# Query and key heads kept in their strips of partitions, in fp32, instead of split rows fetched from device memory

**Trace summary.** How to read it: one execution, slowest core, us unless ns; L and a number is a source line. 1 busy time by engine, 2 the same in 40 slices (tenths; PEclk the granted TensorE clock), 3 DMA queues, 4 the chain that set the end, 5 groups by cost and what they waited for, 6 DMA issues and landing times.

```text
span 1052.6 us, 17989 instructions
## 1 busy us (share of the span) xinstructions
PE 837.5 (80%) x4780; PEld 539.3 (51%) x4780; DVE 730.2 (69%) x2127; ACT 653.0 (62%) x1158; POOL 127.0 (12%) x316
## 2 busy tenths in 40 slices
PE   2468777888699878988788877898689888887956
PEld 0355445555365545645456544565356455565535
DVE  1266555796577858687487966688586875868774
ACT  3356555676575747766576756767477766765643
POOL 5101000130001201111011301012011110101000
PEclk9779988999899989999899998999899998999988
DMA  6798999999999999999899998999999999999910
GB/s 124 263 345 300 331 318 331 332 329 351 309 325 331 318 332 300 329 333 344 296 322 341 330 341 300 325 318 336 311 306 329 337 333 320 323 328 347 332 46 21
DMA packets 74694, 320.68 MB, mean 305 GB/s; under 512 B 15728, under 2 KB 17392, under 8 KB 41840
## 3 DMA queue, kind: packets, MB, share of 16 engines
q1 hardware_dynamic: 71632, 319.15, 91.6%
q10 hardware_dynamic: 2976, 0.66, 0.3%
HBM read 165.88 MB, written 149.68 MB: 300 GB/s over the span
## 4 chain that ended last, share of the span: by engine, by line
DMA 36%; PE 29%; SPq 10%; DVE 10%; issue 8%; ACT 4%; ACTq 1%; DVEq 0%; POOL 0%
DMA q_rows<-q_split 18%; DMA raw<-raw 14%; PE pv_ps L1147 8%; PE act_ps L1129 7%; PE act_ps L1101 6%; PE ac_ps L1113 4%; SPq L366 4%; DVE score L801 3%; DVE score L811 3%; SPq L443 2%; DMA q_split<-split 2%; ACT raw L609 2%; DMA score<-raw 2%; SPq L379 2%; PE aux_ps L1010 1%
## 5 line engine op out<-in xcount | busy, mean ns | idle before, releaser
L617 ACT ACTIVATE prob_t<-act_ps 128x512 f32<-128x512 f32 x512 | 287.9, 606 | 177.1 <-PE act_ps L1129 170.3
L811 DVE TENSOR_SCALAR score<-score,row_max 128x512 f32<-128x512 f32 x512 | 245.4, 500 | 206.7 <-PE ac_ps L1113 141.7
L609 ACT ACTIVATE raw<-act_ps 128x512 f32<-128x512 f32 x512 | 271.3, 607 | 182.4 <-PE act_ps L1101 177.8
L1129 PE MATMUL act_ps<-ident,score 128*128 128x128 f32 x2048 | 315.6, 290 | 71.2 <-DVE score L811 58.8
L1129 PEld LDWEIGHTS act_ps<-ident,score 128*128 128x128 f32 x2048 | 255.4, 149 | 183.6 <-issue 102.5
L801 DVE CUSTOM_DVE_ANT_0 score<-ac_ps,score 128x512 f32<-128x512 f32 x512 | 340.8, 684 | 10.1 <-DMA score<-raw 10.1
L1113 PE MATMUL ac_ps<-k_rows,q_rows 128*128 128x512 f32 x512 | 244.4, 505 | 22.4 <-DVE row_max L801 21.7
L1101 PE MATMUL act_ps<-pos_rows,q_rows 128*128 128x512 f32 x512 | 175.6, 448 | 87.0 <-DMA q_rows<-q_split 86.9
L1101 PEld LDWEIGHTS act_ps<-pos_rows,q_rows 128*128 128x128 f32 x512 | 94.5, 203 | 178.5 <-issue 91.1
L1147 PE MATMUL pv_ps<-prob_t,v_cols 128*32 128x512 f32 x1024 | 144.6, 640 | 0.8 <-ACT prob_t L617 0.8
L1113 PEld LDWEIGHTS ac_ps<-k_rows,q_rows 128*128 128x128 f32 x512 | 98.7, 203 | 55.1 <-DVE row_max L801 42.4
(11 more groups left out here) (108 smaller groups left out, 505.5 us busy)
## 6 DMA issues: line engine op xcount, KB each, us to landing
raw<-raw SPq DMA_DIRECT2D x128, 1026.0 KB, 7.2
score<-raw SPq DMA_DIRECT2D x128, 1024.0 KB, 9.5
q_rows<-q_split SPq DMA_DIRECT2D x128, 128.0 KB, 8.4
q_split<-split SPq DMA_DIRECT2D x32, 256.0 KB, 5.3
k_rows<-k_split SPq DMA_DIRECT2D x256, 32.0 KB, 7.5
k_split<-split SPq DMA_DIRECT2D x16, 256.0 KB, 8.3
x_prep<-L_attn_x SPq DMA_DIRECT2D x8, 256.0 KB, 5.4
o_sum<-heads_out SPq DMA_DIRECT2D x128, 16.0 KB
```

Of the source, the lines that this page charges most:

```text
L609: nc.scalar.activation(raw[:, k % 2, it, 1:ROW], act_ps[it][:], ACT.Copy).then_inc(raw_copied, 1)
L617: nc.scalar.activation(prob_t[:, prob_slot((k - LAG_EXP) % H), jt, :], act_ps[jt][:], ACT.Exp, scale=SCALE).then_inc(exp_done, 1)
L811: nc.vector.tensor_scalar(s, s, row_max[:, c:c + 1], None, ALU.subtract).then_inc(shifted_max, 1)
L1129: last = nc.tensor.transpose(act_ps[jt][:, it * P:(it + 1) * P], score[:, slot, it, jt * P:(jt + 1) * P], ident[:])
```

**Starting point.**

| quantity | value |
|---|---|
| three timed runs | 1059.3, 1056.34, 1054.87 us |
| the profiled execution | 1054.35 us, span of the records 1052.6 us |
| TensorE busy | 837.5 us (80%) |
| VectorE busy | 730.2 us (69%) |
| ScalarE busy | 653.0 us (62%) |
| GpSimd busy | 127.0 us (12%) |
| DMA queue of SyncE | 319.15 MB, 91.6% of 16 engines' span |
| mean granted TensorE clock | 0.929 |

**Task.**

```python
xn = layernorm(layernorm(x)) * gamma + beta
q, k, val = (xn @ Wq + bq), (xn @ Wk + bk), (xn @ Wv + bv)     # 16 heads of 8
p = (pe @ Wpos)                                                # 512 positions, 16 heads of 8
AC = einsum('bihd,bjhd->bhij', q + u, k)
BD = relative_shift(einsum('bihd,jhd->bhij', q + v, p))        # rows of 512 re-cut out of rows of 513
out = softmax((AC + BD) / sqrt(128)) @ val                     # per head
x = x + out @ Wf + bf
x = x + layernorm(gelu(layernorm(x) @ ternary(W_fc).T)) @ ternary(W_proj).T
```

**Modification.** Queries stay in the partitions where the projection puts them, in two copies (with u and with v). Head h has the partitions 8h to 8h+7; four heads share a strip of 32. Keys and encodings are kept in four copies, each of which holds one head of every strip and zeros for the others, so that a product over the 32 partitions of a strip is the product of one head. Both score products are plain fp32 and use a row strip of TensorE; the heads are taken in an order in which neighbouring steps lie in different strips, and content and position products are issued in turn. Position scores use two PSUM banks and transposed scores the other two, where both shared four. The heads' results gather in one PSUM bank over two groups, and two pairs of products with 0/1 matrices bring heads and sums into place. SyncE's stores and loads of queries, keys, encodings and heads go.

```diff
 BANK_USES = [(1, "start", "tern", "gamma"), (4, "start", "tern", "fc_t"), (5, "start", "tern", "proj_t"),
              (1, "start", "vals", "v"), (3, "start", "tail", "h0"), (4, "start", "tail", "h1"),
-             (5, "start", "tail", "h2"), (6, "start", "tail", "h3"), (7, "start", "tail", "proj"),
-             (8, "start", "prep", "xn_t"), (9, "start", "prep", "q"), (10, "end", "post", "attn_out"),
+             (5, "start", "tail", "h2"), (6, "start", "tail", "h3"), (6, "end", "post", "sums"), (7, "start", "tail", "proj"),
+             (8, "start", "prep", "xn_t"), (9, "start", "prep", "q"), (10, "start", "post", "heads"),
+             (10, "end", "post", "attn_out"),
...
-        q_rows = sb("q_rows", [P, RING, S], F32R)
-        k_rows = sb("k_rows", [P, RING, S], F32R)
-        pos_rows = sb("pos_rows", [P, H, S], F32R)
+        qc_t = sb("qc_t", [P, 2, S])
+        qp_t = sb("qp_t", [P, 2, S])
+        k_masked = sb("k_masked", [P, 2, STRIPS, S])
+        pos_masked = sb("pos_masked", [P, STRIPS, S])
...
+        def raw_bank(it):
+
+            return act_ps[it % 2]
+
+        def turn_bank(jt):
+
+            return act_ps[2 + jt % 2]
...
+        def head_of(k):
+
+            return STRIPS * (k % STRIPS) + k // STRIPS
+
+        def strip_of(k):
+
+            return slice(STRIP * (k % STRIPS), STRIP * (k % STRIPS) + STRIP)
...
@@ SyncE: store_split, load_q and load_k go, and so do the loads of o_sum and o_t @@
-                        dst, moved, first = ((o_sum, sums_moved, HD), (o_t, heads_moved, 0))[half]
-                        for i in range(GROUP):
-                            row = (gl * GROUP + i) * HD
-                            sp.dma_start(dst[row:row + HD, :], heads_out[32 * i + first:32 * i + first + HD, gl % 2, :]
-                                         ).then_inc(moved[gl % 2], 16)
...
@@ GpSimd: lo_parts goes; v_cols of odd heads lie in the upper half of their 32 columns @@
@@ ScalarE @@
-                hi = nc.scalar.activation(split[:, kind, 0, :], aux_ps[:], ACT.Identity, bias=bias)
-                hi.then_inc(aux_free if last else split_full, 1)
...
+                    nc.scalar.activation(qc_t[:, odd, :], aux_ps[:], ACT.Identity, bias=bqu_c).then_inc(qc_ready, 1)
+                else:
+                    nc.scalar.activation(qp_t[:, odd, :], aux_ps[:], ACT.Identity, bias=bqv_c).then_inc(aux_free, 1)
+
+            def prep_k(b, odd, heads):
+
+                if 0 in heads:
+                    act.wait_ge(aux_filled, bank_index(b - 1, "k") + 1)
+                for v in heads:
+                    nc.scalar.activation(k_masked[:, odd, v, :], aux_ps[:], ACT.Identity, bias=bk_own[:, v:v + 1],
+                                         scale=own[:, v:v + 1]).then_inc(aux_free if v == STRIPS - 1 else k_ready, 1)
...
-                nc.scalar.activation(raw[:, k % 2, it, 1:ROW], act_ps[it][:], ACT.Copy).then_inc(raw_copied, 1)
+                nc.scalar.activation(raw[:, k % 2, it, 1:ROW], raw_bank(it)[:], ACT.Copy).then_inc(raw_copied, 1)
...
                     raw_copy(b, k, 0)
                     raw_copy(b, k, 1)
-                    in_middle(b, o)
+                    in_middle(b, o, odd)
+                    exponential(b, k, 0)
+                    exponential(b, k, 1)
                     raw_copy(b, k, 2)
                     raw_copy(b, k, 3)
-                    for jt in range(T):
-                        exponential(b, k, jt)
-                    at_end(b, o)
+                    exponential(b, k, 2)
+                    exponential(b, k, 3)
+                    at_end(b, o, odd)
...
@@ VectorE @@
+            nc.vector.memset(pick_heads[:], 0.0).then_inc(zeroed_dve, 1)
+            nc.vector.memset(pick_sums[:], 0.0).then_inc(zeroed_dve, 1)
+            dve.wait_ge(made, 3)
+            nc.vector.tensor_reduce(own_8[:], ident[:].rearrange("p (h d) -> p h d", h=H), AX.X, ALU.add).then_inc(owned, 1)
+            dve.wait_ge(owned, 1)
+            nc.vector.tensor_reduce(own[:], own_8[:].rearrange("p (s v) -> p v s", s=STRIPS), AX.X, ALU.add).then_inc(owned, 1)
+            dve.wait_ge(zeroed_dve, 2)
+            for half in range(2):
+                for part, pick in enumerate((pick_heads, pick_sums)):
+                    nc.vector.tensor_copy(
+                        pick[:, half, :].rearrange("p (i c e d) -> p c i e d", i=GROUP, c=2, e=2)[:, half],
+                        ident[:].rearrange("p (i e c d) -> p c i e d", i=GROUP, c=2, e=2)[:, part]).then_inc(picked, 1)
+            dve.wait_ge(owned, 2)
             dve.wait_ge(prep_w_loaded, N_PREP_W * 16)
+            nc.vector.tensor_scalar(bk_own[:], own[:], bk_c, None, ALU.mult).then_inc(setup, 1)
...
+            for v in range(STRIPS):
+                nc.vector.tensor_scalar(pos_masked[:, v, :], aux_ps[:], own[:, v:v + 1], None, ALU.mult
...
+                if unit(b, k, LAG_OUT) is None or (k - LAG_OUT) % (2 * GROUP) != 2 * GROUP - 1:
+                    return
+                pair = turn(b, k, LAG_OUT, 2 * GROUP)
+                dve.wait_ge(pv_done, pair * (2 * T) + 2 * T)
+                nc.vector.tensor_copy(heads_out[:, (k - LAG_OUT) // (2 * GROUP) % 2, :], pv_ps[:]).then_inc(heads_copied, 1)
...
+            def take_sums(b):
+                dve.wait_ge(aux_filled, bank_index(b, "sums") + 1)
+                nc.vector.tensor_copy(o_sum[:], aux_ps[:]).then_inc(aux_free, 1)
+
+            def invert_sums(b, t):
 
                 if t == 0:
-                    for i in range(2):
-                        dve.wait_ge(sums_moved[i], pb * 128 + 128)
+                    dve.wait_ge(aux_free, bank_index(b, "sums") + 1)
                 tile = slice(t * P, (t + 1) * P)
                 nc.vector.reciprocal(o_sum[:, tile], o_sum[:, tile]).then_inc(sum_recip, 1)
 
-            def divide_heads(pb, t):
-
-                if t == 0:
-                    for i in range(2):
-                        dve.wait_ge(heads_moved[i], pb * 128 + 128)
-                tile = slice(t * P, (t + 1) * P)
-                dve.wait_ge(sum_recip, pb * T + (t + 1))
-                nc.vector.tensor_tensor(o_t[:, tile], o_t[:, tile], o_sum[:, tile], ALU.mult).then_inc(post_on, 1)
+            def divide_heads(b):
+
+                dve.wait_ge(aux_filled, bank_index(b, "heads") + 1)
+                dve.wait_ge(sum_recip, (b - 1) * T + T)
+                nc.vector.tensor_tensor(o_t[:], aux_ps[:], o_sum[:], ALU.mult).then_inc(aux_free, 1)
...
@@ TensorE @@
+                if use in ("sums", "heads"):
+                    pick = pick_sums if use == "sums" else pick_heads
+                    if use == "sums":
+                        pe.wait_ge(picked, 4)
+                        pe.wait_ge(heads_copied, b * 2)
+                    for half in range(2):
+                        last = nc.tensor.matmul(aux_ps[:], pick[:, half, :], heads_out[:, half, :],
+                                                start=(half == 0), stop=(half == 1))
...
-            def raw_scores(b, k, it):
+            def raw_scores(b, k, it, odd):
                 n = unit(b, k)
                 if n is None:
                     return
-                slot = k // 2 % RING
-                if it == 0 and k % 2 == 0:
-                    pe.wait_ge(q_loaded[slot], turn(b, k, 0, 2 * RING) * 32 + 32)
-
-                if not fixed(n) or n > LAG_EXP:
-                    pe.wait_ge(exp_done, (n - LAG_EXP - 1) * T + (it + 1))
-                elif n > 0:
-                    pe.wait_ge(raw_copied, n * T - T + (it + 1))
-                nc.tensor.matmul(act_ps[it][:], q_rows[:, slot, it * P:(it + 1) * P], pos_rows[:, k, :],
-                                 start=True, stop=True).then_inc(raw_done, 1)
-
-            def content_scores(b, k, it):
+                if it == 0 and k == 0:
+                    pe.wait_ge(aux_free, bank_index(b - 1, "q") + 1)
+                if not (fixed(n) and n == 0 and it < 2):
+                    pe.wait_ge(raw_copied, n * T + (it - 1))
+                rows = strip_of(k)
+                nc.tensor.matmul(raw_bank(it)[:], qp_t[rows, odd, it * P:(it + 1) * P], pos_masked[rows, k // STRIPS, :],
+                                 start=True, stop=True, tile_position=(rows.start, 0)).then_inc(raw_done, 1)
+
+            def content_scores(b, k, it, odd):
                 n = unit(b, k, LAG_SCORE)
                 if n is None:
                     return
-                slot, q_slot = (k - LAG_SCORE) % RING, (k - LAG_SCORE) // 2 % RING
-                if it == 0:
-                    pe.wait_ge(k_loaded[slot], turn(b, k, LAG_SCORE) * 32 + 32)
+                i, batch = (k - LAG_SCORE) % H, b if k >= LAG_SCORE else b - 1
+                mine = odd if k >= LAG_SCORE else 1 - odd
+                if it == 0 and i == 0:
+                    pe.wait_ge(qc_ready, batch + 1)
+                    pe.wait_ge(k_ready, batch * (STRIPS - 1) + (STRIPS - 1))
+                    pe.wait_ge(aux_free, bank_index(batch - 1, "k") + 1)
```

(123 more changed lines are left out.)

91 lines of the change are left out of this document (13 added, 78 removed).

**Outcome.** Slower: a run takes 18.9% more time than it did.

The changed kernel took 1.189 times the time of the kernel before (95% interval 1.184 to 1.194; kernel before 1053.9 us in the same comparison), so about 1253 us. The forecast was 1000 us and faster. The profiled execution spans 1243.6 us against 1052.6. The plain median of ten executions is 1274.5 us, because seven of them ran at a lower granted clock of TensorE (0.903 to 0.917), and these are not in the ratio. A span of 1239.3 us came with a mean clock of 0.939, one of 1284.7 us with 0.906: span times clock is 1164 us both times, and 1158 to 1171 us over all twelve executions, as it should be where TensorE's work sets the time.

What follows compares the result with a forecast made beforehand. Transfers bound the kernel before; without most of them, TensorE becomes tightest: 837.5 + 178 = about 1015 us, part of it overlapping tails, against 917 us for transfers. Forecast 1000 us, range 935 to 1105 us.

Steps and rivals of the forecast that it cites:

- about 917 us: Whole kernel: 277 MB of remaining transfers at 325 GB/s, 852 us, plus some 65 us at start and drain.
- The rival that the prediction named: TensorE's score products: row strips overlap for half of each product, 125 us in all, about 1125 us; slower overall had 0.28.
- no overlap at all: TensorE's score products: content and position products in row strips would not run side by side, giving near 1300 us.
- the sum of TensorE's work: TensorE over the whole kernel: 837.5 us before plus 178 us from the change, about 1015 us.
- The added terms: TensorE: 512 overlapping content and position pairs at 1.1 us, 563 us, and gathers of about 35 us.
- The term taken off: TensorE: old content and position products in the reduced format, 244.4 and 175.6 us, 420 us together.
- the tails: TensorE: part of the 1015 us is instruction ends of about 0.2 us that overlap the next instruction.

**Why the prediction was wrong.**

**What held.** The prediction said that transfers bound the kernel before, and that what is left of them without queries, keys, encodings and heads would allow about 917 us. With those transfers gone and the gathers in their place (products still in the reduced format but without low parts, four heads summed over all 128 partitions, in the old order) the kernel took 987.3 us, 0.926 times the time before (0.920 to 0.932). It also took it that a content and a position product in different row strips overlap. They do: they start within 0.01 us of each other, and a chunk of two pairs takes 1.92 us, against 3.53 us when the same products go over all partitions. The Trainium skill, TensorE: Matmul & The Clock Gate, section "Why this matters for your kernels", says the same of small row counts, that products in distinct row groups run concurrently. The rival that the prediction named, only half of each pair overlapping, is thereby wrong, although its 1125 us lay nearer to the result than the forecast, and the 1300 us that it gave for no overlap at all nearer still: that is chance.

**The step that failed: the sum of TensorE's work.** The prediction took TensorE's busy time of 837.5 us, took off 420 us for the old score products and added 563 + 35 us for pairs and gathers, which gave 1015 us. Measured were 1145.4 us, 130 more, and the time before was 1056 us, so a right sum would have forecast a slower kernel. Where the 130 us lie shows when each TensorE record is counted only up to the start of the next one:

| us of TensorE | before | changed |
|---|---|---|
| score products | 351.7 | 552.0 |
| gathers | 0 | 33.5 |
| transposes of the scores | 227.2 | 279.8 |
| products with the values | 136.1 | 137.2 |
| all else | 122.5 | 142.9 |

The added terms were right: 552.0 and 33.5 us. The term taken off was 68 us too large. The busy times of the two old groups (244.4 and 175.6 us) contain the ends of records that overlap their neighbours, and the neighbours stay; the products were worth 352 us and not 420. And the work that the change leaves alone was put at its old price, but it went from 486 to 560 us, 74 us more, of which the transposes are 53. Eight transposes ahead of a score product take 1.02 us in the changed kernel at the full clock (210.94 to 211.96 in its timeline); in the kernel before they take 0.84:

```profile
548.91 1.09 PE L1129 MATMUL act_ps<-ident,score 128*128 128x128 f32 x8
549.75 0.71 PE L1113 MATMUL ac_ps<-k_rows,q_rows 128*128 128x512 f32 x2
550.30 0.63 PE L1101 MATMUL act_ps<-pos_rows,q_rows 128*128 128x512 f32 x2
550.86 1.07 PE L1147 MATMUL pv_ps<-prob_t,v_cols 128*32 128x512 f32 x8
551.86 0.74 PE L1101 MATMUL act_ps<-pos_rows,q_rows 128*128 128x512 f32 x2
552.43 0.60 PE L1051 MATMUL aux_ps<-ident,hid 128*128 128x128 f32 x4
552.87 0.60 PE L1129 MATMUL act_ps<-ident,score 128*128 128x128 f32 x4
553.22 0.48 PE L1113 MATMUL ac_ps<-k_rows,q_rows 128*128 128x512 f32 x1
553.54 0.60 PE L1129 MATMUL act_ps<-ident,score 128*128 128x128 f32 x4
553.90 0.48 PE L1113 MATMUL ac_ps<-k_rows,q_rows 128*128 128x512 f32 x1
554.31 1.07 PE L1147 MATMUL pv_ps<-prob_t,v_cols 128*32 128x512 f32 x8
```

These are start, length and instruction. From its start to the next group's, the eight score products of a head hold the engine for 0.55 + 0.56 + 0.57 + 0.32 + 0.41 = 2.41 us at the full clock, although their lengths say more. The two chunks that replace them hold it for 3.84 us (a chunk is two pairs of a content and a position product, 1.92 us). The Trainium skill, Perfetto Trace Analysis, says at its head that matmul busy time is a bad metric because matmuls are pipelined; these rows agree, as 420 us of it were worth 352.

**The second part of the same step: work taken for time.** The prediction set the time at this sum, as if the engine would never wait and the tails could even be taken off. TensorE stood idle for 98 us. 1145.4 + 98.2 is the measured span of 1243.6 us.

**What the main cause is.** The fp32 score products fill TensorE: 92% busy over the kernel and 149.4 of 157 us in the middle, where it was 80% before. With these products back in the reduced format (one record each, low parts left out) and everything else of the change kept, the kernel took 1122.4 us instead of about 1253, and TensorE was busy for 930.3 us of a profiled execution instead of 1145.4, even at a mean clock of 0.818. No other limit showed in the changed kernel: four shared banks, with pairs kept and the products ahead of the transposes, gave 1265.0 us, and in its twelve executions, at clocks of 0.903 to 0.939, span times clock stayed within 1158 to 1171 us. The change still costs 6.8% in the reduced format, so fp32 accounts for 12 of the 18.9% and the parts below for the rest.

**Costs that the prediction did not see.** Two more parts of the change cost time, and would have kept it from gaining even in the reduced format. First, the new order of issue with two and two banks: alone on the kernel before it cost 6.8% (1117.8 us), and on the kernel without the transfers it turned 987.3 into 1077.0 us. In the changed kernel, where TensorE is full, four shared banks and the old order on ScalarE won nothing (1265.0 us), so the prices of the parts do not add up: in steps from 0.926 the ratio goes to 1.013 with the order and the banks, to 1.068 with the strips and to 1.189 with fp32. Second, with strips the granted clock is lower: same format, same order, 0.935 to 0.952 over all rows and 0.817 to 0.839 in strips for the reduced products, 0.994 (one execution) and 0.903 to 0.939 for the fp32 ones.

**What to carry to other kernels.**

When a change takes work off an engine and puts other work on it, take both from the spacing of starts in the timeline, not from the busy time of groups, which counts the overlapping ends of records as if they would go too; and ask what the new neighbours do to the work that stays (here 74 us). Compare the new sum with the time before for every engine: to give a bound of transfers away for one of TensorE pays only if TensorE stays clearly below it. A change made of several parts is to be tried with each part alone; here the part that gains (no transfers, -7.4%) was timed without the fp32 strips and without the new order, in a kernel that sums four heads per product and drops the low parts; a kernel that has it and keeps single heads and fp32 accuracy was not tried.

**What the runs showed of the hardware.**

- The clock of TensorE was lower with products in 32-row strips. With strips in place of all 128 rows the mean granted clock went from 0.994 to 0.935 (fp32, profiled executions) and from 0.944 to 0.818 (reduced). For fp32 part of this can be waiting, as TensorE was idle for 62 us over all rows and 98 us in strips; for the reduced products it was idle for 229 and 202 us, so waiting does not explain it. With the products in strips and the old order of issue the clock was 0.792 at 97% busy. The windows view of that kernel (us, busy PE, PEld, DVE, ACT, POOL; clock, DMA share, GB/s) shows the fall to the lower level, ahead of which TensorE had been idle for 0.54 us of 13, and the 80 us behind it:

```profile
670.00:683.00 13.00, 12.46 (x60) 6.11 (x60) 8.87 (x29) 7.62 (x14) 2.91 (x12) 1.00 0.64 212
684.00:724.00 40.00, 40.00 (x101) 17.43 (x102) 11.68 (x31) 11.87 (x20) 0.00 (x0) 0.50 0.44 135
724.00:764.00 40.00, 38.65 (x92) 15.62 (x90) 11.43 (x40) 10.67 (x18) 4.64 (x20) 0.50 0.34 106
```

  Whether it is the rows in use, the changes between strips and full rows, or the operands (four heads in a sum over all rows, one in a strip) was not taken apart. The two levels show in the changed kernel's timeline, where a content record at the half level (1.2 GHz) takes 1.06 us and starts every 0.85 us, and at the full level (2.4 GHz) 0.59 us every 0.43 us; the engine had idled 2.31 us shortly before this stretch:

```profile
602.16 1.97 PE L1079 MATMUL act_ps<-ident,score 128*128 128x128 f32 x8 [2.31 <-DVE score L761]
...
605.07 1.06 PE L1066 MATMUL ac_ps<-k_masked,qc_t 32*128 32x512 f32 x1
...
605.92 1.06 PE L1066 MATMUL ac_ps<-k_masked,qc_t 32*128 32x512 f32 x1
...
616.40 0.59 PE L1066 MATMUL ac_ps<-k_masked,qc_t 32*128 32x512 f32 x1
...
616.84 0.59 PE L1066 MATMUL ac_ps<-k_masked,qc_t 32*128 32x512 f32 x1
```

- A record in one strip takes as long as one over all rows, 0.43 us at the full clock, once the engine is in strips. The Trainium skill, TensorE: Matmul & The Clock Gate, section "Why this matters for your kernels", puts it so too: "K=32 single mm = same time as K=128; gain is tile concurrency". The record spacing agrees. A whole kernel need not: with half of its strip products unpaired it took 1753.5 us at a clock of 0.792, with full rows 1473.6 us at 0.994, and only the clock makes the first the longer, as span times clock is 1393 and 1463 us.
- Products in different strips did not start in the order in which they were issued. With two content products issued ahead of two position products in another strip, the first position product started at 606.09, beside the first content product (606.07) and ahead of the second (607.04).
- Changing from full rows to strips costs about 0.2 us: eight transposes behind a product with the values take 0.93 us ahead of full-row score products and 1.02 us ahead of strips, and the first record of a chunk takes 0.53 instead of 0.43 us. At two chunks per head that is 256 x 0.2 = about 50 us at the full clock, an estimate from these rows. It is more where a chunk lies between transposes (1.03 us for eight of them instead of 0.87). The Trainium skill, TensorEngine Tiling (Array Packing), section "Key Properties", says that a change of tiling mode drains the engine, and these rows agree with that.
